# Attention 1: the maximum subtracted on VectorE, lag by lag, in place of a product with a negative identity on TensorE

**Trace summary.** How to read it: one execution, slowest core, us unless ns; L and a number is a source line. 1 busy time by engine, 2 the same in 40 slices (tenths; PEclk the granted TensorE clock), 3 DMA queues, 4 the chain that set the end, 5 groups by cost and what they waited for, 6 DMA issues and landing times.

```text
span 581.9 us, 7652 instructions
## 1 busy us (share of the span) xinstructions
PE 514.8 (88%) x2926; PEld 402.3 (69%) x2930; DVE 365.6 (63%) x650; ACT 258.7 (44%) x459; POOL 140.8 (24%) x97
## 2 busy tenths in 40 slices
PE   3999998898869695799998979999787998999996
PEld 2666543774435353799998968686754886999995
DVE  1376779455896866486775464877356654755553
ACT  2452422137999460265543332443354625644421
POOL 0370000001585693056680004600000060000000
PEclk9999999899998997799999997999999989999999
DMA  9930000016000008900004000000394000000000
GB/s 294 302 158 0 2 1 0 1 53 272 1 0 1 1 0 324 423 38 0 1 2 146 1 0 1 1 1 2 101 444 188 1 1 1 1 1 1 0 1 24
DMA packets 5683, 40.61 MB, mean 70 GB/s; under 512 B 596, under 2 KB 1632, under 8 KB 4368
## 3 DMA queue, kind: packets, MB, share of 16 engines
q1 hardware_dynamic: 5648, 40.12, 17.9%
HBM read 39.79 MB, written 0.33 MB: 69 GB/s over the span
## 4 chain that ended last, share of the span: by engine, by line
PE 67%; DVE 18%; issue 5%; ACT 5%; POOL 3%; DMA 1%; POOLq 0%; DVEq 0%; ACTq 0%
PE bank L541 19%; PE bank L570 8%; PE bank L571 8%; PE bank L572 8%; PE bank L832 5%; DVE SCR L1393 2%; PE bank L649 2%; PE bank L598 2%; PE bank L659 1%; DVE PAT L1685 1%; DVE SCR L1671 1%; PE bank L722 1%; POOL SCR L2670 1%; PE bank L1134 1%; PE bank L1113 1%
## 5 line engine op out<-in xcount | busy, mean ns | idle before, releaser
L2689 POOL TENSOR_TENSOR BIG_R<-BIG,WTOK_R 128x768 fp32r<-128x768 f32 x24 | 46.6, 1958 | 42.6 <-ACT WTOK_R L2272 42.6
L541 PE MATMUL bank<-H,PAT 128*128 128x160 f32 (+1 forms) x256 | 37.5, 302 | 2.5 <-issue 1.2
L570 PE MATMUL bank<-PAT_R,BIG_R 128*128 128x320 f32 x128 | 39.6, 309 | 0.0
L541 PEld LDWEIGHTS bank<-H,PAT 128*128 128x128 f32 (+1 forms) x256 | 34.6, 187 | 5.5 <-issue 3.4
L2172 ACT ACTIVATE SQ<-ZX 128x320 f32<-128x320 f32 x16 | 7.5, 469 | 57.9 <-DVE ZX L1431 57.6
L570 PE MATMUL bank<-WTOK_R,BIG_R 128*128 128x320 f32 x96 | 31.7, 330 | 0.4 <-DVE SCR L1743 0.4
L541 PE MATMUL bank<-WTOK,BIG 128*128 128x512 f32 x72 | 31.1, 592 | 0.0
L1671 DVE TENSOR_TENSOR SCR<-SCR,bank 128x1280 f32<-128x1280 f32 x18 | 26.0, 1484 | 7.8 <-PE bank L815 7.8
L572 PE MATMUL bank<-WTOK_R 128*128 128x320 f32 x96 | 30.8, 321 | 0.0
L571 PE MATMUL bank<-WTOK_R 128*128 128x320 f32 x96 | 30.8, 321 | 0.0
L2324 ACT ACTIVATE SCR<-PAT 128x640 f32<-128x640 f32 x36 | 26.8, 822 | 8.0 <-PE bank L832 8.0
(11 more groups left out here) (414 smaller groups left out, 1404.4 us busy)
## 6 DMA issues: line engine op xcount, KB each, us to landing
BIG<-in_w_exp SPq DMA_DIRECT2D x2, 4608.0 KB, 13.4
BIG<-in_w_fh SPq DMA_DIRECT2D x2, 4096.0 KB, 22.7
PAT<-in_patches SPq DMA_DIRECT2D x16, 256.0 KB
PAT<-in_w_l SPq DMA_DIRECT2D x1, 4096.0 KB, 15.0
WTOK<-in_w_tok SPq DMA_DIRECT2D x1, 2304.0 KB, 15.4
PAT<-in_w_l SPq DMA_DIRECT2D x1, 2192.0 KB, 8.5
WMAM<-in_w_mam SPq DMA_DIRECT2D x1, 2048.0 KB, 18.1
WTOK<-in_w_f SPq DMA_DIRECT2D x1, 2048.0 KB, 8.1
```

Source lines behind the costliest of these rows:

```text
L541: ins = pe.matmul(out, w[:, k, m0:m1], x[:, k] if xs is None else xs(k), start=(k == 0), stop=(k == tiles - 1))
L570: pe.matmul(out, wl, x, start=(first and k == 0), stop=False)
L2689: pool.tensor_tensor(BIG_R[:, c], BIG[:, c], exact(exp_hi[e % 2][:, at:at + PART]), ALU.subtract).then_inc(*did("w_lo"))
```

**Old kernel.**

| | before |
|---|---|
| median of 3 runs | 588.29 us (586.98 to 589.27) |
| profiled execution, its own time | 583.84 us |
| span of its trace | 581.9 us |
| mean granted TensorE clock | 0.97 |
| TensorE matmul busy | 514.8 us (88%) |
| TensorE weight load busy | 402.3 us (69%) |
| VectorE busy | 365.6 us (63%) |
| ScalarE busy | 258.7 us (44%) |
| GpSimd busy | 140.8 us (24%) |
| chain that ended last | TensorE 67%, VectorE 18%, issue 5%, ScalarE 5% |

**Reference program.**

```python
q = (x @ wq.T).reshape(b, s, H, HD).transpose(0, 2, 1, 3)
k = x @ wk
v = x @ wv
q = _rope(q, cos[None, None], sin[None, None])
k = _rope(k, cos[None], sin[None])
scores = jnp.einsum('bhqd,bkd->bhqk', q, k) / np.float32(np.sqrt(HD))
scores = jnp.where(causal[None, None], -jnp.inf, scores)
w = jax.nn.softmax(scores, axis=-1)
out = jnp.einsum('bhqk,bkd->bhqd', w, v)
out = out.transpose(0, 2, 1, 3).reshape(b, s, d)
return out @ wo.T
```

**Change tried.** The maximum is subtracted by VectorE, lag by lag, from the scores in PSUM into the SBUF tile that Exp works on; Exp then reads and writes that tile. The 20 shift matmuls of each half, the negative identity in the weights (128 columns of the load) and the function `shift` go, and TensorE's program has `values(0)` where `shift(0)` stood.

```diff
 # weights
-                        ("rel_c", L, HD1), ("rel_s", L, HD1), ("minus", 1, P)])
+                        ("rel_c", L, HD1), ("rel_s", L, HD1)])
 # TensorE
-                def shift(f):
-                    top = tokens(s1m[f])
-                    pe.wait_ge(S["s1_max"], f + 1)
-                    for m in range(CT):
-                        o = take(("s1 shifted", f, m), "s1_exp", bank=4 + CT * f + m, count=2 * f + 1)
-                        for d in LAGS:
-                            ins = pe.matmul(lag1(o, d), w["minus"][:, 0], top[:, m, :, d:], start=False, stop=True,
-                                            skip_group_check=True)
-                        ins.then_inc(*fills(("s1 shifted", f, m)))
...
                 scores(0)
                 keys(1)
-                shift(0)
+                values(0)
                 scores(1)
-                values(0)
                 values(1)
-                shift(1)
                 total(0)
                 total(1)
 # VectorE, in most(f)
                     for d in range(1, L):
                         if d > 1:
                             dve.wait_ge(*did.latest())
-                        tt(top[:, :, :, d:], top[:, :, :, d:], lag1(sc, d), ALU.max)\
+                        tt(top[:, :, :, d:], top[:, :, :, d:], lag1(sc, d), ALU.max).then_inc(*did())
+                    dve.wait_ge(*did.latest())
+                    for d in LAGS:
+                        tt(lag1(s1e[f], d), lag1(sc, d), top[:, :, :, d:], ALU.subtract)\
                             .then_inc(*did("s1_max" if d == L - 1 else None))
 # ScalarE
                 def exps(f):
-                    for m in range(CT):
-                        act.wait_ge(*filled(("s1 shifted", f, m)))
-                    act_fn(s1e[f], scores1(f), ACT.Exp).then_inc(*did("s1_exp"))
+                    act.wait_ge(S["s1_max"], f + 1)
+                    act_fn(s1e[f], s1e[f], ACT.Exp).then_inc(*did("s1_exp"))
```

More of the change, by code:

```diff
@@ L2849, in layout @@
     w_l1 = [wt(wq[:, (heads + straight).reshape(-1)]), wt(wk[:, straight]), wt(wk[:, turned]), wt(np.tile(wv, (1, 8))),
-            wt(g["L1_attn_wo"].T), rep((np.cos(ang) / 4).astype(f)), rep((side * np.sin(ang) / 4).astype(f)),
-            -np.eye(P, dtype=f)]
+            wt(g["L1_attn_wo"].T), rep((np.cos(ang) / 4).astype(f)), rep((side * np.sin(ang) / 4).astype(f))]
     w_f1 = [wt(g["L3_ffn_w1_w"].T), wt(g["L3_ffn_w2_w"].T)]
```

**Effect.** The edit hardly moved the run time (+0.49%).

The changed kernel took 590.26 us (median of 20 executions, 588.05 to 593.53) against 587.79 us before (20 executions): ratio 1.0049, 95% interval 1.0029 to 1.0070. It is slower by about half a per cent, where 586.7 us was forecast. Over all executions on record the medians are 588.10 us for the kernel before (90 executions) and 590.12 us for the changed one (32), 2.0 us apart. A median here is over all executions of a kernel, a ratio only over those within 1.5% of its fastest, so the two can differ by some tenths of a per cent.

What follows compares the result with a forecast made beforehand. The chain of waits was taken to run mostly through TensorE, where the shift held up the second Exp; 588.3 less 1.75 us gave 586.5, said as 586.7 us for handovers, range 584.9 to 590.0.

Steps and rivals of the forecast that it cites:

- The subtraction costs 1.5 us a half on VectorE: Five added subtractions per half, put at 1.5 us because five products of the same shapes took 1.46 us.
- the second Exp comes 1.75 us sooner: Second half: Exp, at 332.86 before, starts near 331.1, and the last output pass behind it about 1.75 us sooner.
- the step between maximum and Exp: Second half: Exp waits 1.5 us for subtractions instead of 2.52 for the shift, so 1.0 us sooner.
- a second maximum that starts sooner: Second maximum follows 0.6 to 0.8 us sooner, as TensorE no longer has the shift ahead of the scores.
- The scores of half 1 were to start about 0.5 us sooner: TensorE, without the shift, starts these scores about 0.5 us sooner, though products of half 1 move back by 1.5 us.
- No second tail: End of the block: the first output pass would end near 334.0, ahead of the second, so it delays nothing.
- The clock may fall in the idle of 3.2 us: TensorE idles between values of half 1 and the first output pass; clock falls to 0.50, time 590.1; chance 25%.
- Its price: Cost of such a clock fall to 0.50 over some 7 us there: about 3.4 us.
- The sum: Whole kernel: 588.3 - 1.75 = 586.5 us, said as 586.7 for a little lost in handovers.

Runs made afterwards that it cites:

- one gap filled: Changed kernel with nine matmuls, results read by nobody, after values of half 1, ahead of the first output pass: 586.59 us, ratio 0.9991.
- values moved: Changed kernel with values of half 0 put behind the scores of half 1 again, as before the change: 588.05 us, ratio 0.9988.

**Why the prediction was wrong.**

The main cause of the measured outcome is TensorE's clock. The change takes 5 us of matmuls out of the attention block and leaves TensorE idle twice, 2.03 us ahead of the scores of half 1 and 3.43 us ahead of the output passes. In these gaps the granted clock fell from 1.00 to 0.50 (from 2.4 to 1.2 GHz), and the matmuls behind them ran at the half clock. With the gaps filled by matmuls whose results nobody reads there was no fall, the block took 30.37 us, and the whole kernel 586.14 us against 589.89 for the changed kernel on the same chip, 3.75 us less. The changed kernel's block took 31.08 us in one trace and 35.22 in the other, where before the change it took 31.06 in both. The executions as a whole point the same way. Of 70 executions of the kernel before whose clock is on record, 38 had a mean granted clock above 0.959; of 32 of the changed kernel, one had. Among those at 0.954 to 0.959 the changed kernel was the faster: a median of 588.65 us (16 executions) against 590.49 (30). So at an equal clock the change gained, and its loss goes with a lower clock; these are means over whole executions and do not say where in the program it fell. The Trainium skill describes the mechanism (TensorE: Matmul & The Clock Gate, section "HAM oscillation — how this bites in real kernels"): a wait between groups of matmuls can send the clock down, so that the next group starts at the lower one. The traces agree that it can: behind the gap of 2.03 us the scores took 3.91 us for 2.49 in two of three traces, and 2.48 in the third, where the clock stayed at 1.00.

Point by point:

- *The subtraction costs 1.5 us a half on VectorE.* Right: 1.46 us.
- *With the shift gone the second Exp comes 1.75 us sooner, and the block with it.* Direction right, size wrong: 0.74 us for the Exp, and 0.69 us for the block at full clock. The forecast had 1.0 us of it from the step between maximum and Exp, which became 1.1 us shorter, and 0.6 to 0.8 us from a second maximum that starts sooner; it started 0.39 us later. The scores of half 1 were to start about 0.5 us sooner, which is at the first of the five products of half 1; they started 0.49 us later. Their banks are those in which the keys of half 1 lie, so they wait for the last product; that was hidden as long as the products were done before TensorE came. With nothing else changed but the keys put in banks 1 and 2, the wait went from 2.03 to 1.10 us and the Exp came 1.66 us sooner. So about 0.9 of the missing 1.0 us is this wait.
- *No second tail: the first output pass ends near 334.0, ahead of the second.* Right only at full clock. With both gaps filled the first pass ended at 335.3 us, 1.1 us later than forecast by the clock of the trace before, because VectorE gets to its operands only behind the subtractions; the second still waited 0.55 us more for VectorE. At the half clock the first pass ran into the second, 40 records without a break in 6.24 us, and held it up.
- *The clock may fall in the idle of 3.2 us that the shift leaves; 25%, time 590.1.* This is the step that failed: the fall stood outside the sum, at 25%, and it is what turned a gain into a loss. The mechanism was right. That 590.1 lies so near to the measured 590.26 is in part luck: it is made of a gain of 1.6 and a loss of 3.4 us, where the block gained 0.69 and gave back 0.71 in one trace and 4.85 in the other. The idle of 1.28 us that had not lowered the clock before was taken as comfort for one of 3.2 us, and the gap of 2.03 us ahead of the scores was not seen at all. The clock fell in the block in all five traces of kernels that had at least one of the gaps open (the changed kernel twice, one gap filled, keys moved, values moved) and in none of the three that had neither (before twice, both filled).
- *Its price.* One fall of 3.4 us cost the block from 0.71 us (31.08 less 30.37, where the passes had idle between them to give up) to 1.42 us (3.91 less 2.49); two falls, 13.6 us at the half clock together, cost 4.85 us (35.22 less 30.37). So a microsecond at the half clock cost 0.2 to 0.4 us here, where the forecast charged 3.4 us for one fall of 7, or 0.5.
- *The sum.* Block: 0.69 us gained, 0.71 to 4.85 given back. With a mean granted clock of 0.9515 (median of 20 executions) the kernel took 590.26 us.

What stays open is how much of the measured 2.5 us is the block's alone. The falls in the rest of the program lie elsewhere in every trace: between the first traces of the two kernels they put 1.74 us ahead of the block and 2.85 us behind it, all in unchanged code, and the unchanged kernel timed against itself gave a ratio of 0.9949. In the second comparison of the same two kernels the ratio was 1.0014 (0.9985 to 1.0044), and its median, 589.89 us, lies inside the forecast range of 584.9 to 590.0 that 590.26 missed by 0.26 us. Outside the block the kernel before spent 34 and 27 us at the half clock in its two traces, the changed kernel 41 and 44, the filled one 31; part of these falls lies ahead of the block, where the change cannot reach, and so few traces do not tell whether the others follow from it. The filled kernel's gain of 0.45% over the kernel before is also more than the 0.69 us of its block.

**What to carry to other kernels.**

Work taken off TensorE can cost more than it saves when it was what lay in a gap: ask what TensorE does in the freed time, and whether the matmuls behind it are on the path. When a product goes, look for waits that it hid, such as a bank that is shared with an earlier operand. When the times of one kernel spread as wide as the expected effect, read the changed block from several traces rather than the span.

**What the runs showed of the hardware.**

- The clock fell within idle gaps as short as 2.03 us, behind some 9 us of full work: with one gap filled TensorE went idle at 327.65, and the clock fell near 329.2 (0.60 is the mean of 329 to 330 us). It need not fall: the same gap of 2.03 us left it at 1.00 in the first trace of the changed kernel, as did one of 2.88 us with the values moved. An idle of 1.28 us never lowered it in the two traces of the kernel before.
- Most falls lasted 3.4 us, even where TensorE was fully busy from the start of its work on; others lasted 6.8, and two 10.2 us, one of them, in the second trace of the changed kernel, with TensorE busy without a break for the last 8.6.
- Whether and where it falls differs between executions of one kernel: the changed kernel spent 3.4 us of its block at the half clock in one trace and 13.6 us in the other. The Trainium skill says the like of the start of a kernel (TensorE: Matmul & The Clock Gate, Part 1): how many of its first matmuls run at the lower clock differs from run to run.
- With the two kernels and the filled one timed on the same chip, the median granted clock orders them as their times do: 0.970 and 586.14 us filled, 0.959 and 588.62 before, 0.954 and 589.89 after.
